# Long cross attentions: the keys' low parts on GpSimd in the steps, and another sharing of the work at a stage's begin

## The edit

In the steps of both stages ScalarE copies a chunk of keys (with the bias, where there is one) from PSUM to a buffer in SBUF, and GpSimd makes the high and the low part from that buffer. Next values or keys in the same bank wait for ScalarE's copy instead of VectorE's low part. ScalarE waits for the low part of the chunk two before, whose buffer it writes. At a stage's begin GpSimd makes the low parts of two of the four context chunks; the high parts of the first four key chunks are made by ScalarE and their low parts by VectorE, both from the buffer; GpSimd goes on to the query blocks without key chunks ahead of them.

```diff
--- before.py
+++ after.py
@@ -923,7 +923,7 @@
                 for c in range(4):
                     self.pe_k(pe, 0, 0, c, 4 + c)
                 for i in range(3 if self.shared else 4):
-                    pe.wait_ge(self.k_lo, 8 * self.U(0) + i + 1)
+                    pe.wait_ge(self.k_kept, 8 * self.U(0) + i + 1)
                     self.pe_v(pe, 0, i, 4 + i)
                 pe.wait_ge(self.v_kept, self.nv(0) + 2)
                 if not self.shared:
@@ -946,7 +946,7 @@
                         if j == 1 and b:
                             self.pe_rows(pe, b - 1)
                         if k[0] < B:
-                            pe.wait_ge(self.k_lo, 8 * self.U(k[0]) + 4 * k[1] + k[2])
+                            pe.wait_ge(self.k_kept, 8 * self.U(k[0]) + 4 * k[1] + k[2])
                             self.pe_k(pe, *k, 7)
                         if later:
                             self.pe_turn(pe, J - 1, (2,))
@@ -990,10 +990,14 @@
                 a, w = self.span(c, "k")
                 pool.tensor_copy(self.xT["hi"][:, :, a:a + w], self.ctx[:, :, a:a + w]).then_inc(self.x_hi, 1)
 
+            def pool_x_low(self, pool, c):
+                pool.drain()
+                a, w = self.span(c, "k")
+                pool.tensor_tensor(self.xT["lo"][:, :, a:a + w], self.ctx[:, :, a:a + w],
+                                   own(self.xT["hi"])[:, :, a:a + w], ALU.subtract).then_inc(self.x_lo, 1)
+
             def pool_k(self, pool, b, m, c):
 
-                if not self.shared:
-                    return
                 a, w = self.span(c, "k")
                 n = 8 * self.U(b) + 4 * m + c
                 pool.wait_ge(self.k_kept, n + 1)
@@ -1001,7 +1005,12 @@
                 for half in range(2):
                     rows_ = slice(64 * half, 64 * half + 64)
                     pool.tensor_copy(self.stacks[rows_, 2 * m + half, a:a + w], self.kept[n % 2][rows_, 0:w])
-                pool.drain().then_inc(self.k_hi, 1)
+                pool.drain()
+                for half in range(2):
+                    rows_, other = slice(64 * half, 64 * half + 64), slice(64 - 64 * half, 128 - 64 * half)
+                    pool.tensor_tensor(self.stacks[other, 2 * m + half, a:a + w], self.kept[n % 2][rows_, 0:w],
+                                       own(self.stacks)[rows_, 2 * m + half, a:a + w], ALU.subtract)
+                pool.drain().then_inc(self.k_lo, 1)
 
             def pool_q(self, pool, b, m):
                 if b:
@@ -1039,8 +1048,9 @@
                 pool.drain().then_inc(self.v_ones, 1)
                 for c in range(4):
                     self.pool_x(pool, 0, c)
-                for c in range(4):
-                    self.pool_k(pool, 0, 0, c)
+                pool.wait_ge(self.x_lo, 4 * self.U(0) + 2)
+                for c in (2, 3):
+                    self.pool_x_low(pool, c)
                 pool.wait_ge(self.q_ready, 4 * self.order + 4)
                 for m in range(K2):
                     self.pool_q(pool, 0, m)
@@ -1057,19 +1067,28 @@
 
 
             def act_k(self, act, b, m, c, at):
+
                 a, w = self.span(c, "k")
                 n = 8 * self.U(b) + 4 * m + c
                 act.wait_ge(self.k_psum, n + 1)
-                if self.shared:
-                    if n >= 2:
+                if n >= 2:
+                    act.wait_ge(self.k_lo, n - 1)
+                    if self.shared:
                         act.wait_ge(self.v_psum, n - 1)
-                        act.wait_ge(self.k_hi, n - 1)
-                    act.activation(self.kept[n % 2][:, 0:w], bank(at, w), ACT.Copy).then_inc(self.k_kept, 1)
-                    return
+                o, i = self.kept[n % 2][:, 0:w], bank(at, w)
+                if self.biased:
+                    act.activation(o, i, ACT.Identity, bias=cols[:, self.bk(m)]).then_inc(self.k_kept, 1)
+                else:
+                    act.activation(o, i, ACT.Copy).then_inc(self.k_kept, 1)
+
+            def act_high(self, act, c):
+
+                a, w = self.span(c, "k")
+                n = 8 * self.U(0) + c
+                act.wait_ge(self.k_kept, n + 1)
                 for half in range(2):
                     rows_ = slice(64 * half, 64 * half + 64)
-                    ins = act.activation(self.stacks[rows_, 2 * m + half, a:a + w], ps[rows_, at, 0:w], ACT.Identity,
-                                         bias=cols[rows_, self.bk(m)])
+                    ins = act.activation(self.stacks[rows_, half, a:a + w], self.kept[n % 2][rows_, 0:w], ACT.Copy)
                 ins.then_inc(self.k_hi, 1)
 
             def bk(self, m):
@@ -1119,6 +1138,7 @@
                 act.wait_ge(stage_done, s)
                 for c in range(4):
                     self.act_k(act, 0, 0, c, 4 + c)
+                    self.act_high(act, c)
                 for i in range(3 if self.shared else 5):
                     self.act_v(act, 0, i, (4, 5, 6, 7, 5)[i])
                 for b in range(B):
@@ -1148,18 +1168,15 @@
                 dve.tensor_tensor(self.xT["lo"][:, :, a:a + w], self.ctx[:, :, a:a + w],
                                   own(self.xT["hi"])[:, :, a:a + w], ALU.subtract).then_inc(self.x_lo, 1)
 
-            def dve_k(self, dve, b, m, c, at):
+            def dve_k(self, dve, c):
+
                 a, w = self.span(c, "k")
-                dve.wait_ge(self.k_hi, 8 * self.U(b) + 4 * m + c + 1)
+                n = 8 * self.U(0) + c
+                dve.wait_ge(self.k_hi, 4 * self.order + c + 1)
                 for half in range(2):
                     rows_, other = slice(64 * half, 64 * half + 64), slice(64 - 64 * half, 128 - 64 * half)
-                    high = own(self.stacks)[rows_, 2 * m + half, a:a + w]
-                    o, i = self.stacks[other, 2 * m + half, a:a + w], ps[rows_, at, 0:w]
-                    if self.biased:
-                        ins = dve.scalar_tensor_tensor(out=o, in0=i, scalar=cols[rows_, self.bk(m)], in1=high,
-                                                       op0=ALU.add, op1=ALU.subtract)
-                    else:
-                        ins = dve.tensor_tensor(o, i, high, ALU.subtract)
+                    ins = dve.tensor_tensor(self.stacks[other, half, a:a + w], self.kept[n % 2][rows_, 0:w],
+                                            own(self.stacks)[rows_, half, a:a + w], ALU.subtract)
                 ins.then_inc(self.k_lo, 1)
 
             def dve_max(self, dve, J):
@@ -1186,7 +1203,7 @@
 
             def dve(self, dve, s):
                 dve.wait_ge(stage_done, s)
-                for c in range(4):
+                for c in range(2):
                     self.dve_x(dve, 0, c)
                 for quad in range(4):
                     dve.wait_ge(self.q_psum, 4 * self.order + quad + 1)
@@ -1202,7 +1219,7 @@
                         .then_inc(self.q_ready, 1)
                     dve.drain()
                 for c in range(4):
-                    self.dve_k(dve, 0, 0, c, 4 + c)
+                    self.dve_k(dve, c)
                 for b in range(B):
                     for j in range(self.nj):
                         k, v = self.slots(b, j)
@@ -1215,8 +1232,6 @@
                         if b or j:
                             for c in (2, 3):
                                 self.dve_turn(dve, J - 1, c)
-                        if k[0] < B:
-                            self.dve_k(dve, *k, 7)
                 for c in (2, 3):
                     self.dve_turn(dve, self.J(B, 0) - 1, c)
                 self.dve_rows(dve, B - 1)
```

## What the kernel has to compute

```
Q = split(layernorm(x) @ Wq.T + bq);  K = split(ctx @ Wk.T + bk);  V = split(ctx @ Wv.T + bv)   # layer 2: one Wq, no biases
scores = einsum('bhqd,bhkd->bhqk', Q, K) / sqrt(16)
attn = softmax(scores, axis=-1)
x = x + merge(einsum('bhqk,bhkd->bhqd', attn, V)) @ Wo.T + bo
```

## Baseline

| | before |
|---|---|
| median of 3 runs | 2763.76 us (2763.14 to 2768.26) |
| profiled execution, its time | 2766.96 us |
| profiled execution, its span | 2765.2 us |
| mean granted TensorE clock | 0.943 |
| TensorE busy | 2482.6 us, 90% of the span |
| VectorE busy | 1617.9 us, 59% |
| ScalarE busy | 1133.8 us, 41% |
| GpSimd busy | 339.0 us, 12% |

### Profiler output for the unedited kernel

One profiled execution on the slowest core, in us unless ns is written; L12 is line 12 of the kernel. 1 busy time (PEld: TensorE's weight loads), 2 busy tenths in 40 slices (PEclk: granted clock), 3 DMA queues, 4 the chain that ended last, 5 costly groups with the idle time before them and its releaser, 6 DMA issues.

```text
span 2765.2 us, 47514 instructions
## 1 busy us (share of the span) xinstructions
PE 2482.6 (90%) x19374; PEld 1868.8 (68%) x19374; DVE 1617.9 (59%) x3283; ACT 1133.8 (41%) x1879; POOL 339.0 (12%) x398
## 2 busy tenths in 40 slices
PE   6999999888888888879989999979998999999678
PEld 3788888645345466568767777757996777777445
DVE  6665564263562647457767777746666666666342
ACT  3333333132322322332256556534444666666421
POOL 1221111000000000110133323200003111111000
PEclk9999999989998889889999999988999999999779
DMA  3000000111001011022100100011211100000232
GB/s 124 25 25 25 25 25 31 36 47 53 22 31 53 0 57 46 24 85 92 66 30 26 41 34 26 2 62 62 92 47 48 49 25 26 26 26 2 77 114 99
DMA packets 74639, 124.70 MB, mean 45 GB/s; under 512 B 5653, under 2 KB 56119, under 8 KB 74424
## 3 DMA queue, kind: packets, MB, share of 16 engines
q1 hardware_dynamic: 74424, 121.66, 12.8%
HBM read 121.12 MB, written 0.52 MB: 44 GB/s over the span
## 4 chain that ended last, share of the span: by engine, by line
PE 69%; DVE 17%; ACT 4%; DVEq 4%; issue 3%; DMA 1%; POOL 1%; POOLq 0%; SPq 0%; ACTq 0%
PE ps L365 8%; PE ps L1402 7%; PE ps L874 6%; PE ps L380 6%; PE ps L1379 5%; PE ps L892 4%; PE ps L859 3%; PE ps L822 3%; PE ps L860 3%; PE ps L243 2%; PE ps L843 2%; DVE scratch L1169 2%; PE ps L251 2%; PE ps L1773 2%; DVE w_all L1177 1%
## 5 line engine op out<-in xcount | busy, mean ns | idle before, releaser
L874 PE MATMUL ps<-consts,w_all 128*128 128x128 f32 (+1 forms) x1664 | 278.6, 281 | 41.6 <-DVE w_all L1177 24.0
L1169 DVE TENSOR_REDUCE scratch<-ps 128x1 f32<-128x512 f32 (+1 forms) x512 | 262.0, 568 | 34.8 <-PE ps L860 31.8
L1111 ACT ACTIVATE w_all<-ps,scratch 128x512 f32<-128x512 f32 (+1 forms) x384 | 256.8, 706 | 53.3 <-DVE scratch L1171 51.3
L1106 ACT ACTIVATE w_all<-ps 128x512 f32<-128x512 f32 x256 | 153.3, 599 | 275.2 <-PE ps L874 275.1
L874 PEld LDWEIGHTS ps<-consts,w_all 128*128 128x128 f32 (+1 forms) x1664 | 195.3, 140 | 90.3 <-issue 34.0
L365 PE MATMUL ps<-rounded 128*128 128x512 f32 x984 | 239.4, 402 | 8.9 <-issue 6.1
L1177 DVE COPY w_all<-ps 128x512 f32<-128x512 f32 (+1 forms) x256 | 125.1, 489 | 198.1 <-PE ps L874 197.4
L365 PEld LDWEIGHTS ps<-rounded 128*128 128x128 f32 x984 | 188.6, 195 | 51.9 <-issue 6.5
L1402 PE MATMUL ps<-scratch 128*128 128x256 f32 (+2 forms) x896 | 205.4, 384 | 0.0
L859 PE MATMUL ps<-rounded,hT_rounded 128*128 128x512 f32 (+1 forms) x512 | 201.4, 393 | 0.6 <-ACT scratch L1085 0.6
L1379 PE MATMUL ps<-rounded,wp_rounded 128*128 128x512 f32 (+1 forms) x768 | 187.2, 380 | 2.9 <-POOL wp_rounded L1339 1.4
(11 more groups left out here) (367 smaller groups left out, 4187.5 us busy)
## 6 DMA issues: line engine op xcount, KB each, us to landing
scratch<-in_ctxT SPq DMA_DIRECT2D x32, 801.0 KB, 5.5
w<-in_w_l SPq DMA_DIRECT2D x16, 1024.0 KB, 7.6
scratch<-in_ctx SPq DMA_DIRECT2D x24, 512.0 KB, 5.2
w<-in_w_l SPq DMA_DIRECT2D x16, 512.0 KB, 4.2
w<-in_w_l SPq DMA_DIRECT2D x27, 256.0 KB, 3.1
scratch<-in_w_l SPq DMA_DIRECT2D x6, 1024.0 KB, 13.2
w<-in_fc_w SPq DMA_DIRECT2D x8, 512.0 KB, 4.4
w<-in_mproj_w SPq DMA_DIRECT2D x4, 1024.0 KB, 7.4
```

The lines of the kernel that those rows point to most:

```text
L874: ins = pe.transpose(ps[0:n, 4, i * P:(i + 1) * P], self.p[J % 2][:, kt * P:kt * P + n], ident)
L1106: act.activation(o, i, ACT.Copy).then_inc(self.pT_act, 1)
L1111: act.activation(self.p[J % 2][:, a:z], ps[:, 0:4, :].rearrange("p a b -> p (a b)")[:, a:z], ACT.Exp, bias=self.st[:, J % 2:J % 2 + 1]).th ...
L1169: dve.tensor_reduce(part[:, c:c + 1], bank(c, self.WIDTHS[c]), AX.X, ALU.max)
```

## Measured

Run time stayed within half a per cent, down by 0.42%.

The changed kernel takes 2754.03 us (median of 8 runs, 2749.61 to 2758.44) against 2764.05 us for the kernel before (8 runs beside them): ratio 0.9958, 95% interval [0.9949, 0.9967]. (Ratios and intervals here are those on record for the runs; they are not the quotients of the medians, which is 0.9964 in this case.) It is faster by about 10 us, half of the 20 us that were forecast, and inside the range.

What follows compares the result with a forecast made beforehand. TensorE was taken to bound both long cross attentions; 10 and 6 us off the two stages' steps and about 3 and 1 us off their begins sum to 20 us off 2763.76, forecasting 2744 us, range 2730 to 2760.

Steps and rivals of the forecast that it cites:

- What bounds the stages: Both long cross attentions: TensorE bounds them, busy 366.54 of 386 us and 407.50 of 427 us in the steps.
- First stage, 10 us off the steps: First stage's steps: taking the keys' low parts off VectorE gives back about half of TensorE's 19.5 us idle, 10 us.
- The way to the other side: Steps: GpSimd's added subtractions delay the next item's context and VectorE's turned copies, 38 us, time 2782 us; expected just to fit.
- Second stage, 6 us off the steps: Second stage's steps: a third of TensorE's 19.5 us idle comes back, 6 us; ScalarE spared one of two instructions per chunk.
- Begins, 4 us: Stage begins: query blocks ahead and VectorE free of two context chunks, about 3 us in the first, 1 us in the second.
- The price on GpSimd: GpSimd's two added subtractions per chunk: each about the 1.05 us of its 128x512 product.

## Looking back

### Why the prediction was right in direction and range, and where its sizes were off

The main cause of the 10 us: in the first stage the low parts of the keys no longer stand in VectorE's queue ahead of the maxima (5.5 us in its steps), and in the second stage ScalarE reaches its copies of the values out of PSUM earlier, because it copies a chunk of keys in one instruction instead of two (nearly all of the 4.6 us in its steps). With the low parts put back on VectorE the first stage returned from 459.6 to 465.2 us (465.6 before the change); the kernel took 0.9994 of its old time, interval [0.9985, 1.0003], as the second stage lost 2.6 us too. With ScalarE's two copies put back the second stage's first step of an item returned from 9.06 to 9.58 us (9.57 before the change), and TensorE's waits for value copies from 6.2 to 10.7 us (10.6 before).

The sum of 20 us was twice what the medians show, 10. Each of its four terms was too large, and the time fell inside the range of 2730 to 2760 us because that range reached down to a gain of 4 us.

- **What bounds the stages**, TensorE, fits what was measured: with the change it was busy for 365.4 of 380.5 us of the first stage's steps and 406.7 of 422.6 of the second's.
- **First stage, 10 us off the steps** was mis-sized: it gave 5.5 us. The prediction took about half of TensorE's idle time there, without asking in which steps the low parts caused it. Of the eight kinds of step (j = 0 to 7 in an item) the change shortened only two, j=1 by 0.43 us and j=7 by 0.57, and j=3 became 0.13 us longer.
- **The way to the other side** was that GpSimd, with both key parts to make, would round the next item's context too late; VectorE waits for the context in order, and its copies of turned tiles follow behind. The prediction expected this chain just to fit. In the first stage it did not. With the context ahead of the key parts (in a run that also had ScalarE's two copies in the second stage, which by themselves left the first at 459.6 us) the first stage took 451.0 us. So the late context costs the changed kernel 8.6 us there, nearly as much as the whole gain. Not all of this is new with the change: j=3 fell to 6.12 us in that run and had taken 6.68 before the change. The kernel before was not run in that order.
- **Second stage, 6 us off the steps** was near in size (4.6 us), but by luck in part: the prediction led with VectorE's relief, which made little of it, and only named ScalarE's single copy, without a term of its own. The first step of each item, which is 0.5 us shorter (0.8 in the first item), makes up 4.4 of the 4.6 us, and it stayed short when the low parts went back to VectorE. The two parts also lean on each other: with two copies on ScalarE the chain over GpSimd grew by 0.7 us and the stage took 517.8 us, more than the 513.4 before the change, and with the low parts back on VectorE it took 511.5 us, against 509.0 with the change.
- **Begins, 4 us** was the step that failed. Up to the first scores the first stage gained 0.5 us and the second lost 0.2, and with the old begins the kernel ran at the same ratio, 0.9958, as with the new. The prediction read the scores' wait behind GpSimd's query blocks and took it away, without asking which wait would end last next. In the first stage it was ScalarE's, 0.46 us earlier than the old one: ScalarE copies the third chunk of keys only after VectorE's first low part (a wait of 2.21 us), and the halves of these low parts took 1.17 us on average, because both operands now come from SBUF while GpSimd builds the query blocks there. With the query blocks held back the halves took 0.70 us and ScalarE's value copy came 1.9 us sooner, but then the scores waited for the query blocks, and the stage took the same 459.6 us. In the second stage the scores came right behind the value matmuls before and after, which the prediction had named as its bound. One thing stays open: in the first stage the first item's first step was 0.9 us shorter with the change, and the next two 1.4 us longer, the first of them behind the late context, the second at a mean granted clock of 0.81. Whether the new begin pays once the context is in time is not shown.
- **On that contention**, the Trainium skill, "SBUF — State Buffer", section "Who interferes with whom", says that a VectorE instruction with two SBUF inputs contends with a GpSimd instruction that reads SBUF, while one with at most one SBUF input, outside the 2-port perf modes, does not; for operations on two tensors it says that they have no 2-port mode. By that rule the low parts should slow down beside GpSimd only when they are read from SBUF. The traces agree: 1.17 us beside GpSimd's query blocks and 0.70 without them, and out of PSUM before the change 0.69 us, also for a half that ran beside a query block.
- **The price on GpSimd**, taken as about 1.05 us per subtraction from its 128x512 product, was a little low: the 64x512 halves took 1.19 us on average, against 0.69 us on VectorE out of PSUM. The Trainium skill, "GPSIMD Engine Reference", section "Engine selection", puts two-input elementwise work at about twice VectorE's time on GpSimd; here it was 1.7 times.

### What to carry to other kernels

Work moved to an idle engine is free only if that engine's queue holds nothing behind it that a busy engine waits for in order: ask what comes next in the helper's queue, and try putting that first (here the first stage took 8.6 us less). A gain read from the idle time of the bounding engine is to be taken step by step, since here five of eight kinds of step in the first stage had nothing to give. When a wait is taken away at the start of a stage, follow the other chains to the same point before counting it: here the next one ended only half a microsecond earlier. And when two runs differ by a few microseconds, compare the granted clock of the stretches too: here the end of one stage took 17.8 or 20.3 us, at mean granted clocks of 0.95 and 0.70.

### What the runs showed of the hardware that was not expected

A 64x512 subtraction on VectorE with both operands in SBUF took 1.17 us while GpSimd worked on query blocks in SBUF and 0.70 us when GpSimd was held back. GpSimd was slowed as well: the second of its 128x512 products at a begin took 1.49 us beside the low parts, and 1.05 us before the change. The first, which began just ahead of VectorE's first half, took 1.05 us in both, and that half took 1.58 us.

In the first stage of the changed kernel TensorE waited 2.36 us for one late copy, and just behind it its granted clock was 0.50, the lower level of 1.2 GHz, for 3.4 us; the step after took 7.82 us at a mean granted clock of 0.81, against 7.08 us at 1.00 in the run in which the wait was gone.
